# Loading four window positions with one register load, and two counts with another, in a graph layer with attention and experts

## The chip, the cores and the metric

The kernel runs on one core of a Trainium2 chip. The metric is the device time of one launch in microseconds (us). The engines named below are PE (TensorE, with PEld for its weight loads), DVE (VectorE), ACT (ScalarE), POOL (GpSimd) and SP (SyncE). A letter q behind a name (DVEq, PEldq) means the engine's sequencer: the part that executes register instructions, branches and semaphore waits and hands the others to the engine, in program order.

## The reference, cut to what matters

```python
xn = _layernorm(x)                       # 12500 nodes, 256 features
def _gcn_layer(x, W, b, edge_weight, edge_src, edge_dst):
    support = x @ W
    msgs = support[edge_src] * edge_weight[:, None]
    agg = jax.ops.segment_sum(msgs, edge_dst, num_segments=N_NODES)
    return agg + b
h = elu(_gcn_layer(xn, W1, b1, ...)); h = elu(_gcn_layer(h, W2, b2, ...))
x = x + h + mix(xn)                      # linear attention, 8 heads, and an MLP
x = x + ffn(_layernorm(x))               # 8 experts, each token to one of them
```

There are 212,500 edges, sorted by their target node. The change lies in the two segment sums; attention, routing and experts are the work around them.

## The kernel before, in words

**Turns.** Each graph layer is one call of `gather` and has 104 turns. A turn takes 2,048 edges, 16 chunks of 128. POOL fetches the source rows of each chunk from memory with one indirect DMA (line 446, into `rows`, two buffers). DVE builds for each chunk a selection matrix `sel` of 64 columns (line 398): in each edge's row the edge's weight stands in the column of its target node, counted from the lowest target of its group of four chunks. PE multiplies rows and selection, and so sums each group of four chunks into a window of 64 nodes (`sums`, line 390). A turn therefore has four windows, `g` = 0 to 3, each with a position of its own in the long table `agg` of all nodes.

**Positions and counts.** A table of 32-bit integers, `m.table`, has a row for each turn: four positions and two counts, `first` and `end`, all known only at run time. When a turn's windows do not hold all of its targets, `first < end`, and a loop runs further windows. DVE needs the four positions to address `agg` and the two counts for the branch; PE needs the counts for the same branch. A number comes from the table into a register of the engine's sequencer by a register load, in the trace a TENSOR_LOAD, and is then checked against its bounds by two register instructions (FUSED_REGOPS and SEQ_ASSERT).

**The end of a turn.** DVE loads the four positions, one at a time (line 480), waits until PE has finished all four windows (`summed`), adds the windows to `agg` (line 404), loads `first` (line 487) and `end` (line 488), takes the branch (line 490) and raises `turn_added` (line 505). PE, which has finished its other work of the turn by then or not, waits for `turn_added` before the first window of the next turn, since the additions read the same `sums` that it will write. POOL may fill a buffer of `rows` again when PE has begun the turn after the one that used it (`rows_used`).

**What else lies in a turn.** Layer 1 computes keys and values of the attention for 128 nodes in each turn, and from the eighth turn on the dense product of 128 nodes whose sums are complete. Layer 2 does the attention itself for 128 nodes and its MLP (`hidden_ps`, line 981, is the last work of PE in a turn), and from the eighth turn on the second dense product, residual, normalisation and router logits (`logits`, line 1260, is the last work of DVE ahead of the register loads). After `turn_added`, DVE begins the queries of the next turn (`q_min`, line 1017), layer 2 only.

The order of all of this is written out by hand on each engine, and engines meet at semaphores. `wait_apart` (line 67 waits, line 66 works out the value) is a wait as an instruction of its own. After the layers come routing, a scatter to the experts and the experts' products, which the change doesn't touch.

Of the kernel before, what the change touches and what calls it, by code (L numbers as in the profile page):

```python
# [13 lines left out]
N = 12500  # L14
# [4 lines left out]
TURN = 4  # L19
# [6 lines left out]
NP = NT * P  # L26
# [36 lines left out]
def wait_apart(engine, semaphore, value, passed):  # L63


    engine.wait_ge(semaphore, value)
    engine.sem_inc(passed, 1)
# [17 lines left out]

class Memory:
    pass


def two_by_two(engine, loops, body, peeled=1):  # L90

    for i in range(peeled):
        for u in range(2):
            body(i, u)
    with engine.Fori(peeled, loops) as i:
        for u in range(2):
            body(i, u)


def before_first(i, u, n):  # L100

    return isinstance(i, int) and 2 * i + u < n
# [234 lines left out]
def gather(nc, m, layer, source, mixer, denser):  # L337
# [4 lines left out]
    with ExitStack() as ctx:  # L342
# [53 lines left out]
        def selection(u):  # L396
            for k in range(SLOTS):
                last = nc.vector.tensor_scalar(sel[:, u, k, :], m.cols[:, :], rel_now[:, u, k:k + 1],  # L398
                                               wgt_now[:, u, k:k + 1], ALU.is_equal, ALU.mult)
            return last  # L400

        def add_window(g, at):
            window = m.agg[:, :, bass.ds(at, WIN)]
            return nc.vector.tensor_tensor(window, window, sums[:, g, :, :], ALU.add)  # L404

        with nc.Block(f"gather{layer}") as block:
            @block.sync
            def _(sp):
                for u in range(2):
                    sp.dma_start(idx[:, u, :], m.in_src[u]).then_inc(idx_loaded[u], 16)  # L410
                    mix.load(sp, u, u)
                mix.load_weights(sp)
                dense.load_weights(sp)

                def turn(i, u):
                    sp.wait_ge(rows_loaded[u][BANKS - 1], 16 * GROUP * SUB * i)
                    sp.dma_start(idx[:, u, :], m.in_src[bass.ds(2 * i + u, 1)].rearrange("o p c -> (o p) c")
                                 ).then_inc(idx_loaded[u], 16)
                    mix.free(sp, i - 1, u)
                    mix.load(sp, 2 * i + u, u)  # L420
                    mix.store(sp, i - 1, u)
                    dense.sp(sp, i - 1, u)

                for i in range(1, dense.peeled):
                    for u in range(2):
                        turn(i, u)
                with sp.Fori(dense.peeled, loops) as i:
                    for u in range(2):
                        turn(i, u)
                mix.load_past(sp)  # L430
                for u in range(2):
                    dense.sp(sp, loops - 1, u)
                mix.stored(sp)
                dense.sp_end(sp)

                sp.wait_ge(m.xe_zeroed, 16 * TURNS)
# [14 lines left out]
            @block.vector  # L451
            def _(dve):
                def take(t, u):

                    nc.vector.tensor_copy(rel_now[:, u, :], m.dst_rel[:, bass.ds(t * SLOTS, SLOTS)]
                                          ).then_inc(rel_ready, 1)
                    nc.vector.tensor_copy(wgt_now[:, u, :], m.wgt[:, bass.ds(t * SLOTS, SLOTS)]  # L457
                                          ).then_inc(rel_ready, 1)
                    dve.wait_ge(rel_ready, 2 * t + 2)
                    selection(u).then_inc(sel_ready, 1)  # L460

                nc.vector.memset(m.agg[:, :, :], 0.0).then_inc(agg_zeroed, 1)
                mix.dve_begin(dve)
                dense.dve_begin(dve)
                take(0, 0)
                dve.wait_ge(agg_zeroed, 1)

                def turn(i, u):
                    t = 2 * i + u
                    dense.dve(dve, i, u, 0)  # L470
                    mix.dve(dve, i, u, 0)
                    if not before_first(i, u, 1):
                        dve.wait_ge(summed, t)
                        dve.sem_inc(m.passed, 1)
                    take(t + 1, 1 - u)
                    mix.dve(dve, i, u, 1)
                    dense.dve(dve, i, u, 1)
                    mix.dve(dve, i, u, 2)
                    dense.dve(dve, i, u, 2)
                    low = [dve.value_load(m.table[0:1, bass.ds(t, 1), g], min_val=0, max_val=N - 1)  # L480
                           for g in range(TURN)]
                    wait_apart(dve, summed, t + 1, m.passed)
                    for g in range(TURN):
                        if g or not before_first(i, u, 1):
                            dve.wait_ge(added, t * TURN + g)
                        add_window(g, low[g]).then_inc(added, 1)
                    first = dve.value_load(m.table[0:1, bass.ds(t, 1), TURN], min_val=0, max_val=NP)
                    end = dve.value_load(m.table[0:1, bass.ds(t, 1), TURN + 1], min_val=0, max_val=NP)
                    wait_apart(dve, added, t * TURN + TURN, m.passed)
                    with dve.If(first < end):  # L490
                        with dve.Fori(first, end) as w:

                            nc.vector.tensor_scalar(rel_now[:, u, :], rel_now[:, u, :], float(-WIN), None,
                                                    ALU.add).then_inc(further_step, 1)
                            dve.wait_ge(further_step, further_steps * w + 1)
                            selection(u).then_inc(further_sel, 1)
                            dve.wait_ge(further_sum, w + 1)
                            for g in range(TURN):
                                at = low[g] + (w - first + 1) * WIN

                                inside = at <= SPARE
                                at = dve.snap(inside * at + (1 - inside) * SPARE).with_bounds(min_val=0, max_val=SPARE)
                                add_window(g, at).then_inc(further_step, 1)
                                wait_apart(dve, further_step, further_steps * w + g + 2, m.passed)
                    dve.sem_inc(turn_added, 1)  # L505
                    mix.dve(dve, i, u, 3)

                two_by_two(dve, loops, turn, dense.peeled)
                mix.dve_end(dve)
                dense.dve_end(dve)  # L510
# [17 lines left out]
            @block.tensor  # L528
            def _(pe):

                pe.sem_inc(rows_used[0], 1)
                mix.pe_begin(pe)
                dense.pe_begin(pe)

                def turn(i, u):
                    t = 2 * i + u
                    first = pe.value_load(m.table[0:1, bass.ds(t, 1), TURN], min_val=0, max_val=NP)
                    end = pe.value_load(m.table[0:1, bass.ds(t, 1), TURN + 1], min_val=0, max_val=NP)
                    mix.pe(pe, i, u, 0)
                    if not before_first(i, u, 1):  # L540
                        wait_apart(pe, turn_added, t, m.pe_passed)
                    wait_apart(pe, sel_ready, t + 1, m.pe_passed)
                    for g in range(TURN):
                        if g % SUB == 0:
                            pe.wait_ge(rows_loaded[u][g // SUB], 16 * GROUP * SUB * (i + 1))
                        last = window_products(g, u, rows_used[1 - u] if g == 0 else None)
                        if g < TURN - 1:
                            mix.pe(pe, i, u, 1 + g)
                        if g == TURN - 2:
                            dense.pe(pe, i, u)  # L550
                    last.then_inc(summed, 1)
                    with pe.If(first < end):
                        with pe.Fori(first, end) as w:
                            pe.wait_ge(further_sel, w + 1)
                            for g in range(TURN):
                                last = window_products(g, u, None)
                            last.then_inc(further_sum, 1)
                    mix.pe(pe, i, u, TURN)

                two_by_two(pe, loops, turn, dense.peeled)  # L560
                mix.pe_end(pe)
                dense.pe_end(pe)
# [1437 lines left out]
```

## Time and profile before

| | |
|---|---|
| time, median of 3 runs | 5452.69 us (5452.37 to 5460.34) |
| the profiled execution | 5457.28 us, span 5455.1 us |
| PE, PEld busy | 77%, 71% of the span |
| DVE busy | 49% |
| POOL busy | 63% |
| ACT busy | 15% |
| mean granted TensorE clock | 0.825 of full speed |

The profile is of one execution, and the rows below are from it; the span is the time from its first instruction to its last. Register loads, branches and waits don't count as busy. A view of waits tells for each instruction how long its engine sat idle ahead of it and what ended that; "issue" stands where the profile shows nothing that the engine waited for, as when its sequencer was at work on register instructions.

### The profile page before, as it was taken

How to read it: one execution, taken by the hardware profiler on the slowest of the kernel's cores; microseconds unless marked ns; L12 is line 12 of the kernel's file. 1: busy time of each engine (PE TensorE's matmuls, PEld its weight loads, DVE VectorE, ACT ScalarE, POOL GpSimd, SP SyncE). 2: the span in 40 equal slices, each digit the busy share in tenths (PEclk: the TensorE clock that was granted, in tenths of full speed). 3: DMA queues.
4: the chain of work that ended last, by engine and by line, in shares of the span. 5: the costliest groups of instructions: out<-in, count | busy, mean ns of one | idle time of the engine just before them, and what ended most of it. 6: DMA issues, size and time to landing. Idle time of an engine off the chain costs nothing. (4 is left out here: it accounts for less than half of the span.)

```text
span 5455.1 us, 91414 instructions
## 1 busy us (share of the span) xinstructions
PE 4213.9 (77%) x25266; PEld 3868.4 (71%) x25267; DVE 2655.7 (49%) x9578; ACT 827.1 (15%) x2507; POOL 3456.1 (63%) x3639
## 2 busy tenths in 40 slices
PE   0577777777777777599888888888888888059998
PEld 0566666666666666588888888888888887048887
DVE  7433333333333333456666666666666665224444
ACT  2001101110111101012222222222222222001111
POOL 0677777777777777577666666666666664532222
PEclk9777777777777777698888888888888888579999
DMA  7444444444444444344444444444444444532121
GB/s 217 135 127 132 131 132 129 132 130 132 129 132 132 130 132 129 94 120 142 135 133 133 135 133 133 135 134 133 134 134 135 134 134 120 156 132 66 67 72 63
DMA packets 409076, 693.82 MB, mean 127 GB/s; under 512 B 108237, under 2 KB 275661, under 8 KB 408893
## 3 DMA queue, kind: packets, MB, share of 16 engines
q0 software_dynamic: 177312, 488.43, 30.9%
q1 hardware_dynamic: 195765, 163.17, 10.0%
q10 hardware_dynamic: 35920, 41.25, 2.2%
q8 instruction: 40, 0.66, 0.0%
q14 instruction: 39, 0.32, 0.0%
HBM read 562.84 MB, written 129.68 MB: 127 GB/s over the span
## 5 line engine op out<-in xcount | busy, mean ns | idle before, releaser
L390 PEld LDWEIGHTS sums<-sel,rows 128*128 128x128 f32 x13312 | 1930.7, 226 | 890.5 <-issue 460.2
L390 PE MATMUL sums<-sel,rows 128*128 128x64 f32 x13312 | 1935.6, 309 | 797.3 <-DVEq L505 427.0
L446 POOL DMA_INDIRECT rows<-h,idx x1664 | 1590.6, 956 | 758.1 <-issue 546.1
L446 POOL DMA_INDIRECT rows<-xn,idx x1664 | 1582.9, 951 | 643.7 <-issue 635.2
L398 DVE TENSOR_SCALAR sel<-cols,rel_now,wgt_now 128x64 f32<-128x64 f32 x3360 | 782.4, 337 | 7.9 <-DVE wgt_now L457 0.2
L404 DVE TENSOR_TENSOR agg<-agg,sums 128x128 f32 x832 | 240.2, 289 | 740.2 <-issue 551.1
L944 PE MATMUL row_ps<-w,hidden 128*128 128x256 f32 x832 | 320.8, 556 | 3.2 <-ACT hidden L1106 3.2
L1805 PE MATMUL y_ps<-w,e_hidden 128*128 128x256 f32 x1248 | 287.1, 390 | 0.0
L1793 PE MATMUL e_hidden_ps<-tokens_t,w 128*128 128x256 f32 x1248 | 280.2, 382 | 4.7 <-DVE e_hidden L1862 3.9
L601 DVE TENSOR_TENSOR pre<-z,b_g 128x256 f32<-128x256 f32 x98 | 41.6, 425 | 492.4 <-PE z L596 492.4
L944 PEld LDWEIGHTS row_ps<-w,hidden 128*128 128x128 f32 x832 | 241.7, 305 | 50.5 <-ACT hidden L1106 3.4
L981 PE MATMUL hidden_ps<-xt,w 128*128 128x128 f32 x1664 | 266.6, 283 | 0.4
L1793 PEld LDWEIGHTS e_hidden_ps<-tokens_t,w 128*128 128x128 f32 x1248 | 238.1, 191 | 40.6 <-DVE e_hidden L1862 6.9
L1805 PEld LDWEIGHTS y_ps<-w,e_hidden 128*128 128x128 f32 x1248 | 242.5, 197 | 33.6
L1733 POOL DMA_INDIRECT out<-y_result,target_i x80 | 79.7, 996 | 294.0 <-DVE y_result L1847 274.0
L981 PE MATMUL hidden_ps<-msg_t,w 128*128 128x128 f32 x1664 | 255.0, 276 | 0.0
L981 PEld LDWEIGHTS hidden_ps<-xt,w 128*128 128x128 f32 x1664 | 221.5, 194 | 19.3 <-ACT msg_t L1102 19.3
L981 PEld LDWEIGHTS hidden_ps<-msg_t,w 128*128 128x128 f32 x1664 | 220.9, 193 | 0.0
L777 PE MATMUL kv_proj<-w_k,kv_xt 128*128 128x256 f32 x416 | 210.1, 661 | 0.0
L1782 PE MATMUL e_turn_ps<-ident,tokens 128*128 128x128 f32 x160 | 27.4, 299 | 190.9 <-DMA tokens<-xe 190.9
L1011 ACT ACTIVATE ln_var<-var 128x1 f32<-128x1 f32 x208 | 42.2, 203 | 860.8 <-DVE var L993 860.8
L777 PE MATMUL kv_proj<-w_v,kv_xt 128*128 128x256 f32 x416 | 171.5, 558 | 0.0
(211 smaller groups left out, 4667.2 us busy)
## 6 DMA issues: line engine op xcount, KB each, us to landing
xe<-zeros ACTq DMA_DIRECT2D x104, 258.0 KB, 4.1
rows<-xn,idx POOLq DMA_INDIRECT x1664
rows<-h,idx POOLq DMA_INDIRECT x1664
w<-in_ffn_w POOLq DMA_DIRECT2D x16, 1024.0 KB
tile<-xn SPq DMA_DIRECT2D x105, 128.0 KB
ln_rows<-in_x SPq DMA_DIRECT2D x52, 256.0 KB
xn<-ln_normed ACTq DMA_DIRECT2D x52, 256.0 KB, 4.3
kv_tile<-xn SPq DMA_DIRECT2D x104, 128.0 KB, 2.2
```

Source lines behind the costliest of these rows:

```text
L390: last = nc.tensor.matmul(sums[:, g, h, :], rows[:, u, k, h * P:(h + 1) * P], sel[:, u, k, :], start=(c == 0), stop=(c == GROUP - 1))
L398: last = nc.vector.tensor_scalar(sel[:, u, k, :], m.cols[:, :], rel_now[:, u, k:k + 1], wgt_now[:, u, k:k + 1], ALU.is_equal, ALU.mult)
L404: return nc.vector.tensor_tensor(window, window, sums[:, g, :, :], ALU.add)
L446: nc.gpsimd.indirect_dma_start(out=rows[:, u, k, :], out_offset=None, in_=source, in_offset=bass.IndirectOffsetOnAxis(ap=idx[:, u, k:k + 1 ...
L601: nc.vector.tensor_tensor(pre[:, :], z, b_g1[:, :], ALU.add).then_inc(pre_ready, 1)
L777: last = nc.tensor.matmul(proj[n][:, 0, :], xt[:, k, :], w[:, k, :], start=(k == 0), stop=(k == KD - 1))
L944: last = nc.tensor.matmul(row_ps[1], hidden[:, o, :], m.w_2[:, o, :], start=(o == 0), stop=(o == F1 // P - 1))
L981: last = nc.tensor.matmul(hidden_ps[:, o, :], m.w_1[:, k, o * P:(o + 1) * P], of, start=(k == 0), stop=(k == 2 * KD - 1))
L1011: nc.scalar.activation(ln_var[:, n, :], var[:, n, :], ACT.Ln).then_inc(log_ready[n], 1)
L1733: nc.gpsimd.indirect_dma_start(out=m.out, out_offset=bass.IndirectOffsetOnAxis(ap=target_i[:, tt:tt + 1], axis=0), in_=result[:, tt, :], i ...
L1793: last = nc.tensor.matmul(hidden_ps[f % HB], w1[u][:, k, f * P:(f + 1) * P], tokens_t[:, k, :], start=(k == 0), stop=(k == KD - 1))
L1805: last = nc.tensor.matmul(y_ps[tt], hidden[:, f, tt * P:(tt + 1) * P], w2[u][:, f, :], start=(f == 0), stop=(f == FC - 1))
```

## The change

On DVE one register load fetches the four positions of a turn and a second one the two counts, and both stand ahead of the wait for `summed`. On PE one load fetches the two counts, where two stood.

```diff
+def load_values(nc, engine, of, most):
+
+    return nc.values_load_multi_w_load_instructions(of, engines=(engine,), min_val=0, max_val=most)[1]
...
-                    low = [dve.value_load(m.table[0:1, bass.ds(t, 1), g], min_val=0, max_val=N - 1)
-                           for g in range(TURN)]
+                    low = load_values(nc, mybir.EngineType.DVE, m.table[0:1, bass.ds(t, 1), 0:TURN], N - 1)
+                    first, end = load_values(nc, mybir.EngineType.DVE, m.table[0:1, bass.ds(t, 1), TURN:TURN + 2], NP)
                     wait_apart(dve, summed, t + 1, m.passed)
                     for g in range(TURN):
                         if g or not before_first(i, u, 1):
                             dve.wait_ge(added, t * TURN + g)
                         add_window(g, low[g]).then_inc(added, 1)
-                    first = dve.value_load(m.table[0:1, bass.ds(t, 1), TURN], min_val=0, max_val=NP)
-                    end = dve.value_load(m.table[0:1, bass.ds(t, 1), TURN + 1], min_val=0, max_val=NP)
                     wait_apart(dve, added, t * TURN + TURN, m.passed)
                     with dve.If(first < end):
...
-                    first = pe.value_load(m.table[0:1, bass.ds(t, 1), TURN], min_val=0, max_val=NP)
-                    end = pe.value_load(m.table[0:1, bass.ds(t, 1), TURN + 1], min_val=0, max_val=NP)
+                    first, end = load_values(nc, mybir.EngineType.PE, m.table[0:1, bass.ds(t, 1), TURN:TURN + 2], NP)
```

DVE's program between the router logits and the first addition of a turn of layer 2, before (ISA rows are register instructions: the address of a word, and its two checks):

```order
L1260 TENSOR_TENSOR logits<-num_ps,gate_b 128x8
L480 ISA
L480 TENSOR_LOAD table
L480 ISA x3
L480 TENSOR_LOAD table
L480 ISA x3
L480 TENSOR_LOAD table
L480 ISA x3
L480 TENSOR_LOAD table
L480 ISA x2
```

The same place in the changed program, whose lines are numbered otherwise; line 92 is the new helper:

```order
L1262 TENSOR_TENSOR logits<-num_ps,gate_b 128x8
L92 ISA
L92 TENSOR_LOAD table
L92 ISA x9
L92 TENSOR_LOAD table
L92 ISA x4
L490 REGISTER_ALU
L409 ISA
L409 TENSOR_TENSOR agg<-agg,sums 128x2x64
```

Four loads have become two; the checks of the six values, two register instructions each, are all there, and those of the counts now stand ahead of the additions.

DVE's program at the end of the same turn, from the third addition on, before (the two counts):

```order
L404 TENSOR_TENSOR agg<-agg,sums 128x2x64
L485 REGISTER_ALU
L404 ISA
L404 TENSOR_TENSOR agg<-agg,sums 128x2x64
L487 ISA
L487 TENSOR_LOAD table
L487 ISA x2
```

The same place in the changed program:

```order
L409 TENSOR_TENSOR agg<-agg,sums 128x2x64
L490 REGISTER_ALU
L409 ISA
L409 TENSOR_TENSOR agg<-agg,sums 128x2x64
L66 REGISTER_ALU
L493 COMPARE_AND_BRANCH
```

Behind the last addition only the wait for it, the branch and `turn_added` are left.

PE's program from the last products of a turn to the first window of the next, layer 2, before:

```order
L981 MATMUL hidden_ps<-msg_t,w 128x128 x2
L95 UNCONDITIONAL_BRANCH
L95 ISA
L537 TENSOR_LOAD table
L537 ISA x2
L538 ISA
L538 TENSOR_LOAD table
L538 ISA x2
L66 REGISTER_ALU
L545 ISA
L390 MATMUL sums<-sel,rows 128x64 x8
```

The same place in the changed program:

```order
L983 MATMUL hidden_ps<-msg_t,w 128x128 x2
L100 UNCONDITIONAL_BRANCH
L100 ISA
L92 TENSOR_LOAD table
L92 ISA x4
L66 REGISTER_ALU
L547 ISA
L395 MATMUL sums<-sel,rows 128x64 x8
```

One of the two loads and one address are gone, and nothing has moved past anything else.

## Rows read from the trace of the kernel before

**Rows 1.** Gathers of both layers: duration in ns (min/median/max), first and last start in us
```profile
L446 POOL DMA_INDIRECT rows<-xn,idx x1664: 942/949/1103, 150.4 to 2248.3; - x185
L446 POOL DMA_INDIRECT rows<-h,idx x1664: 941/949/1201, 2281.4 to 4597.0; - x185
```

**Rows 2.** Instructions of line 505, `turn_added`: 95 turns of layer 1, then of layer 2
```profile
L505 DVEq EVENT_SEMAPHORE  x95: 21/21/21, 350.9 to 2242.1; - x95
...
L505 DVEq EVENT_SEMAPHORE  x95: 21/21/21, 2482.8 to 4596.9; - x95
```

**Rows 3.** Timeline of POOL in layer 2: start, us, instruction, [idle before, what ended it]
```profile
3218.21 0.94 POOL L446 DMA_INDIRECT rows<-h,idx  x1 [0.30 <-issue]
3219.46 0.95 POOL L446 DMA_INDIRECT rows<-h,idx  x1 [0.30 <-issue]
3220.71 0.94 POOL L446 DMA_INDIRECT rows<-h,idx  x1 [0.30 <-issue]
...
3227.84 0.95 POOL L446 DMA_INDIRECT rows<-h,idx  x1 [1.88 <-issue]
```

**Rows 4.** Waits of POOL, then PE, layer 1 (335 to 2243 us): total us, times, longest
```profile
POOL rows L446 <- PE sums L390: 7.6, 25, 0.3
...
PE sums L390 <- DMA rows<-xn,idx: 285.5, 103, 4.8
```

**Rows 5.** Waits of POOL, then PE, in layer 2 (2470 to 4600 and 4617 us)
```profile
POOL rows L446 <- PE sums L390: 175.2, 64, 3.4
...
PE sums L390 <- DVEq L505: 198.0, 92, 2.6
```

**Rows 6.** Waits of DVE in layer 2 (2470 to 4617 us)
```profile
DVE agg L404 <- issue: 312.4, 94, 3.6
DVE q_min L1017 <- issue: 169.9, 95, 2.4
DVE stats L989 <- PE row_ps L944: 99.4, 78, 2.0
```

**Rows 7.** Timeline of all engines around one turn's end in layer 2
```profile
3214.74 1.89 PE L390 MATMUL sums<-sel,rows 128*128 128x64 f32 x16
...
3216.69 0.15 DVE L1260 TENSOR_TENSOR logits<-num_ps,gate_b 128x8 f32 x1
...
3220.16 1.55 DVE L404 TENSOR_TENSOR agg<-agg,sums 128x128 f32 x4 [3.32 <-issue]
...
3220.99 0.61 PE L981 MATMUL hidden_ps<-msg_t,w 128*128 128x128 f32 x4
...
3223.78 2.67 PE L390 MATMUL sums<-sel,rows 128*128 128x64 f32 x16 [2.19 <-DVEq L505]
```

**Rows 8.** Line 480 in that turn: the four loads, their addresses and checks
```profile
L480 DVEq FUSED_REGOPS  x8: 57/127/190, 3216.6 to 3219.6; - x8
L480 DVEq TENSOR_LOAD <-table x4: 287/298/726, 3216.7 to 3219.2; - x4
L480 DVEq SEQ_ASSERT  x4: 23/23/33, 3217.3 to 3219.8; - x4
```

**Rows 9.** Line 480 in a turn of layer 1: the same
```profile
L480 DVEq FUSED_REGOPS  x8: 57/124/190, 1209.5 to 1212.0; - x8
L480 DVEq TENSOR_LOAD <-table x4: 288/294/298, 1209.6 to 1211.7; - x4
L480 DVEq SEQ_ASSERT  x4: 23/23/23, 1210.2 to 1212.3; - x4
```

**Rows 10.** Lines 487 (first row) and 488 behind the additions in that turn of layer 2
```profile
L487 DVEq FUSED_REGOPS  x2: 64/127/190, 3221.4 to 3221.9; - x2
...
L488 DVEq SEQ_ASSERT  x1: 23/23/23, 3222.8 to 3222.8; - x1
```

**Rows 11.** Line 505 in that turn, and a register instruction of line 66
```profile
L505 DVEq EVENT_SEMAPHORE  x1: 21/21/21, 3223.2 to 3223.2; - x1
...
L66 DVEq ALU_OP  x1: 40/40/40, 3222.9 to 3222.9; - x1
```

**Rows 12.** Two turns of layer 2: busy time (instructions) of each engine, PEclk, DMA, GB/s
```profile
3200.55:3223.75 23.20, 20.78 (x136) 19.32 (x136) 14.31 (x54) 4.74 (x16) 15.30 (x16) 0.85 0.43 130
3223.78:3245.40 21.62, 19.27 (x137) 18.15 (x138) 14.03 (x54) 4.75 (x16) 14.40 (x15) 0.92 0.44 128
```

**Rows 13.** Lines 537 and 538, PE's loads, at the turn's end in layer 2
```profile
L537 PEldq TENSOR_LOAD <-table x1: 293/293/293, 3220.0 to 3220.0; - x1
...
L538 PEldq SEQ_ASSERT  x1: 18/18/18, 3221.3 to 3221.3; - x1
```

## The prediction

> **What bounds the kernel now.** I first split the span into stages, then asked in each who waits for whom, and then followed one turn's end.
>
> The gathers give the stages: layer 1 runs from 150 to 2248 us, layer 2 from 2281 to 4597 us [rows 1]. The marks of `turn_added` give the mean turn: (2242.1 − 350.9)/94 = 20.12 us in layer 1 and (4596.9 − 2482.8)/94 = 22.49 us in layer 2 [rows 2]. POOL's own pace is a gather every 1.25 us [rows 3], and 16 of them make 20.0 to 20.1 us. So layer 1 runs at POOL's pace. The waits say the same: POOL's longest wait for PE there is 0.3 us, its ordinary gap, and PE waits 285 us for rows [rows 4].
>
> In layer 2 it is the other way round. POOL waits for PE, 175.2 us in 64 times, and PE waits for `turn_added`, 198.0 us in 92 times, 2.15 us each [rows 5]. DVE sits idle 3.32 us per turn ahead of the additions and 1.79 us behind them, both with "issue" as the reason, so its sequencer is at work [rows 6]. One turn shows the chain. PE's last window ends at 3216.63, DVE's logits start at 3216.69, the additions only at 3220.16; PE's last product ends at 3221.60, and its next window starts at 3223.78, 2.19 us later [rows 7]. The idle time ahead of the additions is the four loads, 3216.6 to 3219.8 [rows 8]. Behind them the two counts take 3221.4 to 3222.8 [rows 10], and `turn_added` comes at 3223.2 [rows 11]. So in layer 2 every register instruction of DVE from the logits to `turn_added` lies on the path that sets the turn. DVE's other idle time, 99.4 us for `row_ps` [rows 6], shows that PE sets part of the turn too, but both start from `turn_added`, so both shift with it.
>
> **What the change costs and saves.**
>
> One single load, where nothing disturbs it: four take 1209.5 to 1212.3, 0.70 us each [rows 9]. By the durations there this is an address (57 ns), the read (293 ns) and the check (190 and 23 ns), with four gaps of about 35 ns. With its gaps an address costs 0.09 us, a read 0.33 and a check 0.28.
>
> The new block ahead of the additions: two addresses (0.18), two reads of a first word (0.66) and six checks (1.69) make 2.53 us; the checks are all kept. To this come four further words, three in the first load and one in the second, at a price w that no row shows. Its lower bound is 0: the words come back together. Its upper bound is 0.25 us, a whole single read of 293 ns less the 40 ns of a register instruction that fetches nothing [rows 11]: each word is a trip of its own. I take w = 0.19, three quarters of the way. The nearest row is the single load, nearly all of whose time is the trip, and the rows show the sequencer's instructions one after the other, with no two reads of it under way at once. The Trainium skill, "Runtime: NRT & Kernel Launch", section "Instruction fetch mechanics", says that a register load costs about 200 ns per register even in bulk; that speaks against the wide load, no row here shows a load of several registers, and by it the gain would be some 4 us smaller than by my value.
>
> In layer 2 reads get disturbed: one of four took 726 ns in the turn shown [rows 8], 0.4 us more than any in the turn of layer 1 [rows 9]. I keep a delay d of 0.25 us in the new block, with bounds 0 and 0.45.
>
> So the additions start later by 2.53 + 4w + d − 3.2 = −0.67 + 0.76 + 0.25 = +0.34 us. What they gain behind: the counts go, 1.4 us, but the wait for the last addition, which the first 0.3 us of them covered (additions end at 3221.71 [rows 7], the counts start at 3221.4 [rows 10]), now shows. I take 1.15. Together `turn_added` comes 1.15 − 0.34 = 0.81 us earlier. With both bounds at their best it is 1.82, at their worst 0.37. PE has room for this: it is idle 2.15 us there, and is free up to 2.19 us before its start. Over 94 turns: 76 us.
>
> The granted clock: of two neighbouring turns one lasts 23.20 us at 0.85 and one 21.62 us at 0.92 of full speed [rows 12], so parts of each run at 1.2 GHz and the rest at 2.4 GHz. The lower clock in them stands behind PE's idle time: the first window after it takes 2.67 us for 16 products, that at the turn's end 1.89 [rows 7]. The mean of 22.49 makes (22.49 − 21.62)/1.58 = 55% long turns, 52 of 94. Less idle time should make fewer of them long; how many, no row shows. Bounds are none and all (82 us). I take a sixth, 9 turns, 14 us, since most of the idle time is left.
>
> Hidden parts. In layer 1 the same block gets shorter, but POOL's pace covers it; without that cover it would be worth about as much per turn as in layer 2. Only the last turn counts: 1 us. On PE the saved load lies at 3220.0 to 3221.3 [rows 13], under products that run to 3221.60: nothing; were it bare, some 0.3 us per turn. No DMA is added, removed or passed.
>
> **The sum.** 76 + 14 + 1 = 91 us off the profiled 5457.3 is 5366. That execution is 4.6 us above the median of the runs, so against the median I predict 5452.7 − 91 = **5362 us**. A measurement of this kernel tells 0.2%, 11 us, from no change.
>
> **Rivals.**
>
> *The further words are free* (w near 0). For it: six checks and two addresses are all that must remain, and the disturbed read shows that time passes in waiting, which several words could share. Against it: no row with two reads at once. The Trainium skill, "DMA: Bandwidth & Descriptors", section "Latency and other measured facts", gives `tensor_load` a floor of about 600 ns that unrolling by four amortizes, which is a price per instruction; the trace disagrees on its size, with 293 ns. Then `turn_added` comes 1.37 to 1.82 us earlier. At 1.6 that is 150 us, and PE's idle time falls to about 0.5 us, so more long turns become short, 15 us or more: 5288 us. It can't go far beyond: POOL's 20.05 us, with a late second gather now and then [rows 3], holds the turn at about 20.2, 2.3 us below now, 215 us in all, 5238.
>
> *Slower: every word is as slow as the disturbed read.* The wide load reads just where the 726 ns read stood. If each of the four further words took 726 − 40 = 0.69 us and the first two words 0.43 more each, the block would take 2.53 + 2.76 + 0.86 = 6.15 us, 2.95 more than before, and `turn_added` would come 1.8 us later: 169 us, 5622 us. It decides from w = 0.39 on (with d = 0.25): there 4w + d eats the 1.82. Against it: in the turn shown one read of four was slow, so the delay looks like a moment and not a rate.
>
> *Nothing measurable*: w between 0.36 and 0.42 cancels the gain to within 11 us. What speaks against another hold at PE's start: the rows of a turn are asked for a whole turn ahead, and PE waits for `turn_added` in 92 of the turns. That the load is not wide is excluded by the program, where one load stands for four.
>
> **How the numbers follow.** My forecast, w from 0.1 to 0.25: 0.55; its own range is 5320 to 5415. Words free or nearly so (5238 to 5320): 0.32. No difference: 0.07. Slower: 0.06. The range of 5260 to 5405 cuts the ends of the first two and leaves out the last two. Faster is 0.55 + 0.32 = 0.87.
>
> **What would show it right or wrong.** The duration of the load of four, about 0.86 us, and of two, about 0.48; near 0.3 for both is the first rival, over 1.5 and 0.8 the second. DVE's idle time ahead of the additions in layer 2 about 3.7 us, behind them about 0.6. PE's wait for `turn_added` about 1.3 us a turn. The mean turn of layer 2 about 21.5 us, that of layer 1 unchanged at 20.1, and POOL's wait for PE in layer 2 shorter but there. I would be wrong if the block's price is off, if PE's wait moves to another semaphore inside the turn instead of going, or if the share of long turns moves more than a sixth.

## The result, and the profile after

The changed kernel takes 5257.86 us (median of 4 runs, 5257.51 to 5262.5) against 5452.53 us before (median of 4, 5447.3 to 5460.34): a ratio of 0.9644, with a 95% interval of 0.9627 to 0.9661, or 194.7 us less. The forecast of 5362 us had the direction and the stage, and about half of the size. The profiled execution after takes 5257.51 us, its span 5255.6 (before 5455.1).

The first view is the page's busy shares in 40 slices of the span, in tenths, for POOL, and PE's granted clock in tenths of full speed, before and then after:

```profile
POOL 0677777777777777577666666666666664532222
PEclk9777777777777777698888888888888888579999
...
POOL 0577777777777777757777777777777774632222
PEclk9867777777777777778999999999999998589999
```

Before, POOL stood at 6 and the clock at 8 through layer 2; now both are a step higher there. So layer 2 has changed, and not only its waits: the clock has too.

The gathers after (line 446 is now 451; layer 1 stands first) answer to [rows 1]:

```profile
L451 POOL DMA_INDIRECT rows<-xn,idx x1664: 941/946/1092, 150.7 to 2243.1; - x185
L451 POOL DMA_INDIRECT rows<-h,idx x1664: 940/946/1201, 2276.4 to 4406.9; - x185
```

And the marks of `turn_added` (line 505 is now 508) to [rows 2]:

```profile
L508 DVEq EVENT_SEMAPHORE  x95: 21/21/21, 349.9 to 2235.9; - x95
...
L508 DVEq EVENT_SEMAPHORE  x95: 21/21/21, 2476.7 to 4404.8; - x95
```

The mean turn of layer 1 is (2235.9 − 349.9)/94 = 20.06 us, as good as unchanged. That of layer 2 is (4404.8 − 2476.7)/94 = 20.51 us, against 22.49. The 199.5 us that the span lost are therefore 186.0 in layer 2's turns (4596.9 − 2482.8 against 4404.8 − 2476.7); 5.0 in the earlier start of its gathers; 1.1 between the first gather and the first mark; and 7.4 behind the last mark. The last three are not shown to come from the change: over all the runs below, layer 2's gathers start anywhere from 2275.8 to 2282.0 us, and 851 to 860 us lie behind the last mark.

The waits of layer 2, DVE's, PE's and then POOL's, answer to [rows 5] and [rows 6] (total us, times, longest):

```profile
DVE agg L409 <- issue: 312.5, 95, 4.2
DVE q_min L1019 <- DVE agg L409: 47.3, 88, 0.8
DVE q_min L1019 <- issue: 3.6, 7, 0.5
...
PE sums L395 <- DVEq L508: 98.3, 84, 2.1
...
POOL rows L451 <- PE sums L395: 7.0, 23, 0.3
```

Ahead of the additions DVE is idle 312.5/95 = 3.29 us per turn, where it was 3.32; behind them (47.3 + 3.6)/95 = 0.54, where it was 1.79. Together that is 3.83 against 5.11: VectorE's chain from the logits to `turn_added` is 1.28 us shorter per turn, where I had forecast 0.81. POOL's wait for PE fell from 175.2 us to 7.0, so its gathers have little slack left.

What the clock did is read best on PE, since a turn is its busy time plus its idle time. The same stretch of layer 2, before and then after (length; busy us and instructions of PE, PEld, DVE, ACT, POOL; granted clock as a share of 2.4 GHz; DMA share; GB/s):

```profile
2500.00:4350.00 1850.00, 1654.19 (x11198) 1539.96 (x11197) 1156.37 (x4349) 389.98 (x1314) 1264.27 (x1322) 0.88 0.45 135
```

```profile
2500.00:4350.00 1850.00, 1664.69 (x12255) 1558.53 (x12254) 1269.14 (x4790) 415.08 (x1442) 1379.46 (x1448) 0.95 0.51 148
```

PE's waits in that stretch, before and then after:

```profile
PE sums L390 <- DVEq L505: 171.8, 80, 2.5
PE row_ps L969 <- ACT msg_t L1094: 19.9, 82, 0.2
```

```profile
PE sums L395 <- DVEq L508: 95.7, 81, 2.1
PE row_ps L971 <- ACT msg_t L1096: 66.4, 90, 0.9
PE hidden_ps L983 <- ACT msg_t L1104: 16.6, 58, 0.4
```

The 1850 us hold 1850/22.49 = 82.3 turns before and 1850/20.51 = 90.2 after. Per turn PE was busy 20.1 us and is busy 18.5 now, for the same 136 instructions, at a mean granted clock of 0.88 and 0.95. It waited 2.09 us for `turn_added` and waits 1.06. And it waited 0.24 us for ScalarE's copies inside the turn and waits 0.92, most likely because a faster PE gets to them sooner. So −1.65 − 1.03 + 0.68 makes the −2.0 of the turn: about half is the wait I counted on, and about half is a clock gain that I had put at a sixth of its possible size, less what the ScalarE waits take back.

### The profile page after: what moved, and what is told of

Its sections match the earlier page's. It is cut to its first block and busy times, and to the rows that moved or that the text cites. A ratio compares the mean times of both kernels' runs of the same rounds, so it can differ in the third digit from the quotient of the medians.

```text
span 5255.6 us, 89454 instructions
## 1 busy us (share of the span) xinstructions
PE 4074.3 (78%) x25266; PEld 3747.3 (71%) x25267; DVE 2650.4 (50%) x9578; ACT 814.5 (15%) x2507; POOL 3445.0 (66%) x3639
## 5 line engine op out<-in xcount | busy, mean ns | idle before, releaser
L395 PEld LDWEIGHTS sums<-sel,rows 128*128 128x128 f32 x13312 | 1888.7, 222 | 768.0 <-DMA rows<-xn,idx 440.8
L395 PE MATMUL sums<-sel,rows 128*128 128x64 f32 x13312 | 1894.5, 305 | 672.9 <-DMA rows<-xn,idx 354.6
L946 PE MATMUL row_ps<-w,hidden 128*128 128x256 f32 x832 | 223.6, 418 | 2.7 <-ACT hidden L1108 2.7
L795 DVE TENSOR_SCALAR k_min<-kv_proj 128x256 f32<-128x256 f32 x104 | 44.1, 424 | 302.3 <-PE kv_proj L779 302.3
L946 PEld LDWEIGHTS row_ps<-w,hidden 128*128 128x128 f32 x832 | 170.1, 215 | 26.1 <-ACT hidden L1108 2.9
L971 PE MATMUL row_ps<-w_m,msg_t 128*128 128x256 f32 x416 | 125.4, 426 | 71.2 <-ACT msg_t L1096 71.2
```

Of the source, the lines that this page charges most:

```text
L395: last = nc.tensor.matmul(sums[:, g, h, :], rows[:, u, k, h * P:(h + 1) * P], sel[:, u, k, :], start=(c == 0), stop=(c == GROUP - 1))
L795: nc.vector.tensor_scalar(k_min[:, :], proj[0][:, 0, :], 0.0, None, ALU.min).then_inc(k_min_ready, 1)
L946: last = nc.tensor.matmul(row_ps[1], hidden[:, o, :], m.w_2[:, o, :], start=(o == 0), stop=(o == F1 // P - 1))
L971: last = nc.tensor.matmul(row_ps[0], msg_t[:, k, :], m.w_m[:, k, :], start=(k == 0), stop=(k == KD - 1))
```

## The experiments

All were timed in three rounds against the kernel before; ratios are given with their 95% intervals. What each theory expected was written before the run. "Chain" below is DVE's idle time ahead of and behind the additions, per turn of layer 2.

### What a wide load costs, and why it costs two different amounts

The loads of line 92 on DVE in the changed kernel (duration in ns, min/median/max; one load of four and one of two per turn): an even turn of layer 1, the odd turn behind it, and an even turn of layer 2:

```profile
L92 DVEq TENSOR_LOAD <-table x2: 357/449/541, 1309.8 to 1311.4; - x2
...
L92 DVEq TENSOR_LOAD <-table x2: 529/750/972, 1327.7 to 1329.9; - x2
...
L92 DVEq TENSOR_LOAD <-table x2: 354/448/543, 3129.2 to 3130.8; - x2
```

The load of two takes 530 to 540 ns in all three, a single load 293: 0.24 us for the further word. The load of four takes 355 ns in even turns, as if its three further words cost 0.02 us each, and 972 in odd ones, 0.23 each. Neither price holds throughout. Two things differ between even and odd turns: they are two copies of the code in the loop's body, and a turn's row of the table has six words, 24 bytes, so that every second row starts 8 bytes past a multiple of 16, counted from the tensor's start (as all multiples below). Two kernels tell these apart. In the first the positions have a tensor of their own, with rows of 16 bytes:

```diff
-        m.table = sb("table", [1, TURNS, TURN + 2], I32)
+        m.places = sb("places", [1, TURNS, TURN], I32)
+        m.table = sb("table", [1, TURNS, 2], I32)
...
-                    low = load_values(nc, mybir.EngineType.DVE, m.table[0:1, bass.ds(t, 1), 0:TURN], N - 1)
+                    low = load_values(nc, mybir.EngineType.DVE, m.places[0:1, bass.ds(t, 1), :], N - 1)
```

> The positions in a tensor of their own, rows of 16 bytes, so that every load of four starts on a multiple of 16 bytes; in the changed kernel rows are 24 bytes apart and only those of even turns do. Theory of place: every load of four takes about 355 ns, in odd turns too (970 ns in the changed kernel), the chain of an odd turn gets 0.61 us shorter, both kinds of turn in layer 2 end near 19.6 to 20.1 us where the gathers (16 of 1.25 us) hold them, and the time is 5205 to 5230 us. Rival, the two copies of the loop's body (even and odd turns are written out one behind the other) make the difference: 355 and 970 ns stay, 5258 us.

In the second the same rows start two words later, so that each lies 8 bytes past a multiple of 16:

```diff
+        places = sb("places", [1, TURNS * TURN + 2], I32)
+        m.places = places[0:1, 2:TURNS * TURN + 2].rearrange("o (t g) -> o t g", g=TURN)
```

> As the one before, but the positions' tensor begins 8 bytes later, so that no load of four starts on a multiple of 16 bytes. Theory of place: 970 ns in all turns, the chain of even turns 0.61 us longer than in the changed kernel, a mean turn of 20.8 to 21.1 us in layer 2 and 5285 to 5320 us. Rival, the loop's copies: 355 and 970 ns as in the changed kernel, 5258 us.

Measured: 5233.62 us (0.96, 0.9584 to 0.9616) and 5338.62 us (0.9781, 0.9765 to 0.9798). The loads of the first kernel, of four from `places` and of two from `table`, in part of layer 1 and in layer 2, and those of the second in the same stretches:

```profile
L92 DVEq TENSOR_LOAD <-places x17: 340/343/347, 1309.5 to 1630.3; - x17
L92 DVEq TENSOR_LOAD <-table x17: 528/532/542, 1311.1 to 1631.9; - x17
...
L92 DVEq TENSOR_LOAD <-places x95: 340/344/636, 2477.6 to 4370.4; - x95
L92 DVEq TENSOR_LOAD <-table x95: 527/731/989, 2479.1 to 4372.2; - x95
```

```profile
L92 DVEq TENSOR_LOAD <-places x17: 959/965/973, 1309.8 to 1632.8; - x17
L92 DVEq TENSOR_LOAD <-table x17: 523/535/543, 1312.0 to 1635.0; - x17
...
L92 DVEq TENSOR_LOAD <-places x91: 961/1328/1715, 2479.3 to 4388.7; - x91
L92 DVEq TENSOR_LOAD <-table x90: 520/536/770, 2481.4 to 4368.8; - x90
```

Both copies of the code take the short time in the first kernel and the long one in the second, so the place of the words decides, and not the copy. Four words that start on a multiple of 16 bytes come for 0.05 us more than one word; 8 bytes off, each further word costs 0.22 us. Lying inside one group of 16 bytes is not enough, though: the two counts do so in every turn, in these kernels (rows of 8 bytes) as in the changed one, and still take 523 to 543 ns undisturbed.

The rows of layer 2 also show where the disturbance in [rows 8] strikes. In the second kernel it is the load of four, with a median 0.36 us above that of layer 1, while the load of two keeps its 0.54. In the first kernel the load of four keeps its time and the load of two behind it goes from a median of 532 ns to 731. So a short load doesn't remove the disturbance; the next read can meet it. Summed over a turn's reads, layer 2 takes 0.45 us more than layer 1 before the change, 0.16 in the changed kernel, 0.19 in the first of these two and 0.38 in the second (means by the traces). The second kernel was slower than I expected, 5285 to 5320 us, for that reason: its chain is 328.1/88 + 46.8/88 = 4.26 us and its mean turn 21.2.

The first kernel, with the next one, is the fastest of the study; it stopped some 4 us above the range that the theory of place had given. Its chain is about 3.5 us, its mean turn (4375.5 − 2482.7)/94 = 20.14 us, and what PE waits for there has changed:

```profile
PE sums L395 <- DMA rows<-h,idx: 50.2, 58, 1.6
PE sums L395 <- DVEq L508: 46.4, 49, 1.2
```

In half of the turns the rows come last now, so POOL's gathers, at 20.06 us a turn in layer 1, hold layer 2 as well. If so, a further cut of the chain is worth nothing. The next kernel is the same without the bounds checks of the four positions, by the prices of [rows 9] some 4 × 0.28 = 1.1 us of the chain that is left:

```diff
+                    low = nc.values_load_multi_w_load_instructions(
+                        m.places[0:1, bass.ds(t, 1), :], engines=(mybir.EngineType.DVE,), min_val=0, max_val=N - 1,
+                        skip_runtime_bounds_check_because="positions are target nodes, which are below N")[1]
```

> As the kernel with positions in a tensor of their own, without the bounds checks of the four positions: 1.1 us less on the chain of each turn. Theory that the gathers now hold layer 2 (16 of 1.25 us): mean turn 20.05 to 20.1 us, 5220 to 5235 us, PE's waits go over to the rows. Theory that VectorE's chain still sets it: 19.0 to 19.4 us a turn, 5130 to 5165 us.

Measured: 5235.25 us (0.96, 0.9584 to 0.9616), the same as with the checks. PE waits for rows in nearly every turn, and for nothing of DVE's chain (its mean turn is 20.18 us):

```profile
PE sums L395 <- DMA rows<-h,idx: 83.2, 87, 2.3
```

### What the move is worth, and the part on PE

The changed kernel with the load of two moved back behind the additions:

```diff
                     low = load_values(nc, mybir.EngineType.DVE, m.table[0:1, bass.ds(t, 1), 0:TURN], N - 1)
-                    first, end = load_values(nc, mybir.EngineType.DVE, m.table[0:1, bass.ds(t, 1), TURN:TURN + 2], NP)
...
+                    first, end = load_values(nc, mybir.EngineType.DVE, m.table[0:1, bass.ds(t, 1), TURN:TURN + 2], NP)
                     wait_apart(dve, added, t * TURN + TURN, m.passed)
```

> The changed kernel with its load of two counts moved back behind the additions. Theory that only the number of trips counts: the 1.2 us of this block move from ahead of the additions to behind them, where the last addition covers 0.3 us of it, so turn_added comes 0.1 to 0.3 us earlier than in the changed kernel, 5235 to 5260 us. Rival, that the gain comes from taking the counts off the stretch behind the additions: 1.1 us more per turn, about 5360 us.

And six single loads, all ahead of the additions, so that only the move is left on DVE:

```diff
-                    low = load_values(nc, mybir.EngineType.DVE, m.table[0:1, bass.ds(t, 1), 0:TURN], N - 1)
-                    first, end = load_values(nc, mybir.EngineType.DVE, m.table[0:1, bass.ds(t, 1), TURN:TURN + 2], NP)
+                    low = [dve.value_load(m.table[0:1, bass.ds(t, 1), g], min_val=0, max_val=N - 1)
+                           for g in range(TURN)]
+                    first = dve.value_load(m.table[0:1, bass.ds(t, 1), TURN], min_val=0, max_val=NP)
+                    end = dve.value_load(m.table[0:1, bass.ds(t, 1), TURN + 1], min_val=0, max_val=NP)
```

> Six loads of one word, all ahead of the additions: the move alone, without wide loads on VectorE. Theory that only the number of trips counts: the block ahead gets 1.4 us longer, 1.2 us go behind, and turn_added comes about 0.2 us later than before the change, 5455 to 5480 us. Rival, that the move makes the gain: 5340 to 5360 us.

Measured: 5251.56 us (0.9634, 0.9618 to 0.965) and 5475.87 us (1.0042, 1.0026 to 1.0059). The waits of DVE with the load of two behind, and with six loads ahead:

```profile
DVE agg L409 <- issue: 181.7, 85, 3.2
DVE q_min L1019 <- issue: 144.7, 93, 1.6
```

```profile
DVE agg L409 <- issue: 395.0, 84, 5.0
...
DVE q_min L1021 <- DVE agg L409: 45.0, 84, 0.8
```

With the counts behind, the chain is 2.14 + 1.56 = 3.70 us, against 3.83 with them ahead; with six single loads ahead it is 4.70 + 0.54 = 5.24, against 5.11 before. Both say the same: the move ahead lengthens the chain by 0.13 us. It takes two counts out from behind the additions, where their first 0.3 us were covered, and puts them where nothing covers them. The whole gain is in the wide loads.

The load of the two counts on PE alone, in the kernel before:

```diff
-                    first = pe.value_load(m.table[0:1, bass.ds(t, 1), TURN], min_val=0, max_val=NP)
-                    end = pe.value_load(m.table[0:1, bass.ds(t, 1), TURN + 1], min_val=0, max_val=NP)
+                    first, end = nc.values_load_multi_w_load_instructions(m.table[0:1, bass.ds(t, 1), TURN:TURN + 2], engines=(mybir.EngineType.PE,), min_val=0, max_val=NP)[1]
```

> The kernel before with PE's two loads of a count merged into one, nothing else. Theory: it lies under PE's last products, no difference, 5447 to 5460 us. Rival, that PE's sequencer comes late to its wait: up to 0.2 us per turn, 5435 us.

Measured: 5454.55 us, 1.0004 (0.9994 to 1.0014). That part is worth nothing.

### What a microsecond of chain is worth

If only the wait counts, 1.28 us of chain is worth 120 us and not 186. To see the slope, one unused single load with its check, some 0.70 us, was added to the changed kernel behind the load of two:

```diff
+                    dve.value_load(m.table[0:1, bass.ds(t, 1), TURN], min_val=0, max_val=NP)
```

> The changed kernel with one more load of one word (and its check) ahead of the additions, whose value is not used: 0.70 us more on the chain of each turn. Theory that the chain alone sets the turn: 94 turns of 0.70 us, 66 us, 5324 us. Theory that a longer chain also leaves PE idle longer and so brings back turns at the lower granted clock: about 1.55 us of turn for each us of chain (as the runs so far: before 22.49 us at 5.11 us of idle DVE around the additions, changed 20.51 at 3.83), 100 us, 5350 to 5370 us.

Measured: 5501.1 us (1.0092, 1.0076 to 1.0109), 243 us above the changed kernel and far above either theory. DVE's idle time behind the additions shows something that neither theory had:

```profile
DVE q_min L1042 <- issue: 137.6, 44, 3.7
```

The line of the loop's branch back, on DVE's sequencer in one of these turns, and the page's row of instruction fetches (packets, MB, share), here and then in the changed kernel:

```profile
L100 DVEq COMPARE_BRANCH  x1: 66/66/66, 3145.3 to 3145.3; - x1
L100 DVEq FUSED_REGOPS  x1: 63/63/63, 3148.8 to 3148.8; - x1
```

```profile
q14 instruction: 264, 2.16, 0.1%
...
q14 instruction: 38, 0.31, 0.0%
```

About every second turn, which is each pass of layer 2's loop, DVE's branch back takes 3.5 us (3145.3 to 3148.8; in the changed kernel 0.3, from 3114.7 to 3115.0), and the instruction queue moved 264 packets where the changed kernel's has 38. The Trainium skill, "Runtime: NRT & Kernel Launch", section "Instruction fetch mechanics", says that a taken branch to a target outside the instructions held at hand waits for a fetch of it; the trace agrees, with 3.5 us for one. Why this kernel's loop has it and the others' not is not settled, but the next kernel shows that it hangs on where the code lies. The same load was put only into the loop's two copies of the turn, and not into the two turns ahead of the loop:

```diff
+                    if not isinstance(i, int):
+                        dve.value_load(m.table[0:1, bass.ds(t, 1), TURN], min_val=0, max_val=NP)
```

> The changed kernel with one more load of one word ahead of the additions, but only in the loops and not in the turns written out ahead of them, so that the loop of layer 2 begins elsewhere in VectorE's program than in the run with the load everywhere, where the branch back took 3.5 us and instruction fetches went from 38 to 264 packets. Theory that this stall belongs to the loop's place in the program: it is gone, fetches near 38 packets, and the time is that of 0.70 us more chain per turn: 5320 to 5330 us if the chain counts once, 5350 to 5370 us with the lower granted clock that idle time brings. Rival, that the stall comes from one load more in the loop: 5480 to 5505 us again.

Measured: 5395.32 us (0.9895, 0.9878 to 0.9911), with 38 packets again. Its waits on DVE and PE in layer 2:

```profile
DVE agg L409 <- issue: 360.0, 86, 4.9
DVE q_min L1021 <- DVE agg L409: 47.0, 87, 0.7
...
PE sums L395 <- DVEq L510: 148.7, 80, 3.0
```

The chain is 4.19 + 0.54 = 4.73 us, 0.90 more than in the changed kernel and not 0.70, and the turn is (4361.2 − 2481.3)/86 = 21.86 us, 1.35 more. So this run, too, lies above both forecasts; a part of that is that the load cost more than its undisturbed 0.70, the rest is the slope. Its forecasts were 5320 to 5330 and 5350 to 5370 us. Put in order, with the mean turn by the marks of `turn_added` and the granted clock of 2500 to 4350 us:

| kernel | chain, us a turn | mean turn, us | clock |
|---|---|---|---|
| six single loads ahead | 5.24 | 22.66 | 0.88 |
| before | 5.11 | 22.49 | 0.88 |
| one more load, in the loop | 4.73 | 21.86 | 0.90 |
| positions 8 bytes off | 4.26 | 21.20 | 0.92 |
| changed | 3.83 | 20.51 | 0.95 |
| counts behind | 3.70 | 20.42 | 0.95 |
| positions apart | about 3.5 | 20.14 | 0.97 |

From 5.24 down to 3.83, 1.41 us of chain are worth 2.15 us of turn: 1.5 for one. Below that the gathers flatten it. The clock rises all along. It doesn't follow from PE's waits alone: the kernel without the checks, which is not in the table because its chain no longer sets the turn, has 0.93, less than the 0.97 of the kernel with them, at the same time; what decides that is open. The last question is whether the clock is a cause. It was raised without touching the chain: in the kernel before, PE was given six products at each turn's end in layer 2, whose result nobody reads; in the changed kernel, three.

```diff
+            for _ in range(6):
+                nc.tensor.matmul(row_ps[0], m.ident[:, :], m.zeros[:, 0:D], start=True, stop=True)
```

> The kernel before with six products of 128x128 by 128x256, whose result nobody reads, behind PE's last products of a turn in layer 2: PE is busy where it was idle for 2.15 us, and VectorE's chain is as it was. Theory that the idle time costs granted clock: the stretches at 1.2 GHz get fewer, the long turns of 23.2 us become turns of about 21.6, 5365 to 5400 us. Rival, that only the chain counts: no gain, 5453 us, or more where the products run past turn_added at the lower clock (up to 1 us in a turn, 5540 us).

> The changed kernel with three products of 128x128 by 128x256, whose result nobody reads, behind PE's last products of a turn in layer 2. VectorE's chain is as in the changed kernel. Theory that what is left of the lower granted clock in layer 2 (turns of 25 us among turns of 19.6 and 20.7) comes from PE's idle time: those turns get fewer and the time is 5220 to 5240 us. Rival, that PE's idle time is too short there to matter: 5258 us.

Measured: 5372.99 us (0.9862, 0.9845 to 0.988) and 5247.45 us (5233.39 to 5261.4; 0.962, 0.9592 to 0.9647). The stretch of 2500 to 4350 us in the kernel before with six products, and in the changed one with three:

```profile
2500.00:4350.00 1850.00, 1748.29 (x12733) 1623.70 (x12732) 1205.35 (x4557) 392.53 (x1376) 1318.43 (x1383) 0.99 0.48 141
```

```profile
2500.00:4350.00 1850.00, 1729.20 (x12874) 1615.90 (x12873) 1276.57 (x4817) 414.02 (x1455) 1386.38 (x1456) 0.98 0.51 148
```

The added products over the same stretch (line 985 in the first, 987 in the second: count, busy us, mean ns of one record; a product has two records):

```profile
L985 PE MATMUL row_ps<-zeros,ident 128*128 128x256 f32 x1032 | 237.0, 379 | 0.0
...
L987 PE MATMUL row_ps<-zeros,ident 128*128 128x256 f32 x540 | 131.5, 380 | 0.0
```

DVE's waits in the first of them, and the longest of PE's:

```profile
DVE agg L404 <- issue: 305.7, 93, 3.6
DVE q_min L1019 <- issue: 167.5, 94, 2.1
...
PE row_ps L969 <- ACT msg_t L1096: 72.3, 86, 0.9
PE hidden_ps L981 <- ACT msg_t L1104: 22.3, 74, 0.4
```

In the first the chain is as long as ever, 305.7/93 + 167.5/94 = 5.07 us, and yet the turn falls to 21.53, by 0.96 us, with the clock at 0.99: work for PE, added to a kernel, made it 79 us faster. So the idle time does cost clock, and the clock is worth about a microsecond a turn. It is at least that, since the added products take 237.0/85.9 = 2.76 us of each turn where the wait that they fill was 2.09, and PE has no wait for `turn_added` left there. PE's other work takes 17.6 us of a turn where it took 20.1. In the changed kernel three products raise the clock to 0.98, but the time is not told from that without them (5220 to 5240 us was expected if the clock still had something to give, 5258 if not); its turn of 20.40 us is close to the gathers' pace. The two filled kernels can't be set against each other to split chain from clock: PE waits for the chain in neither, and the 1.13 us between their turns is about what the added products differ by, 2.76 against 1.45 us.

## Why the prediction was right or wrong

**The stage and the path: right.** Layer 2 had 186.0 of the 199.5 us, on the path that was named: DVE's register instructions, `turn_added`, PE's next window. Layer 1 stayed at POOL's pace. PE's own wide load gave nothing, alone as well. PE's wait went down and did not move to another semaphore at the turn's start. A part of it did move inside the turn, which the prediction had named as a sign of being wrong: the waits for ScalarE grew by 0.68 us a turn. POOL's wait for PE got shorter, as forecast, but it all but went.

**The price of a further word, w = 0.19: the mean a little high, the form wrong.** I reasoned that each word is a trip of its own, or that all come back together, and took one price. Both happen: 0.02 us in the load of four when it starts on a multiple of 16 bytes, 0.23 when it starts 8 bytes off, and 0.24 in the load of two wherever it starts. The Trainium skill, "Runtime: NRT & Kernel Launch", section "Instruction fetch mechanics", gives about 200 ns per register even in bulk; the trace agrees for the load of two (0.24) and the load of four off the multiple (0.23), and not for the load of four on it (0.02). The four further words cost (3 × 0.02 + 3 × 0.23)/2 + 0.24 = 0.61 us on average, where 4w was 0.76.

**The disturbance, d = 0.25: too high.** Ahead of the additions DVE is idle 3.29 us, where 3.66 was forecast. The words make 0.15 of these 0.37, and d, which measured 0.16, makes 0.09; the rest is not accounted for. What the forecast of d rested on was one turn with one slow read; the mean before the change was 0.45 a turn, so its fall to 0.16 is part of the gain. Why it fell is open, since the kernels with shorter and longer loads show 0.19 and 0.38. Behind the additions 0.54 remain, where 0.64 was forecast. Together the chain is 1.28 us shorter and not 0.81: 120 us, where the sum had 76. This term was too small by 44 us.

**The clock, 14 us: the step that failed most.** "I take a sixth, 9 turns" rested on most of the idle time being left. PE's wait was halved, from 2.09 to 1.06 us a turn, and the clock went from 0.88 to 0.95, more than half of the way to the 0.99 of the filled kernel, and not a sixth. That kernel, whose chain is that of before, shows at least 0.96 us a turn at stake, 90 us; the bound of 82 us that the text had worked out was itself too low, since it took a turn at 0.92 of full speed for the best. Of the measured turn the clock has 0.70 us if a microsecond of chain counts as one (1.98 − 1.28), or 0.97 by PE's own account (1.65 less busy, 0.68 more waiting for ScalarE): 66 to 91 us, where the sum had 14. This split is an estimate. Chain and clock together are 186 against 90: two terms were too small, the clock by at least 52 us and the chain by the rest, and no row stood behind the sixth. The range reached to 5260, and the time fell 2 us below it.

**The rivals.** "The further words are free" had the nearer time, 5288 us, but not for its reason: half of the loads of four and all loads of two are not free. Its 150 us of chain were too many and its 15 us of clock too few, so that the nearness is luck. It was right on the limit, though: it put layer 2's floor at 20.2 us a turn, and the kernels that reached it stand at 20.14 and 20.18. "Slower" needed w above 0.39; the slowest load of four measured, 1911 ns in the kernel with the counts behind, is 0.54 per further word, but the median in layer 2 of the kernel with its positions 8 bytes off is 0.35. That the disturbed read is "a moment and not a rate" was right in that one read meets it, and wrong in that it comes in most turns: in the kernel before, the second of the four reads has a median of 686 ns in layer 2.

**Where the gain was put.** The working had the additions start 0.34 us later and credited 1.15 to the counts gone from behind them. The sum of the two holds. But read as a plan it points at the wrong edit: the move ahead costs 0.13 us, and merging the loads gives all.

## What to carry to other kernels

A register load of four words should start on a multiple of 16 bytes: here that alone, with the positions in a tensor of their own, made 24 us on top of the change. Don't expect the same of two words. Where PE waits a moment in every turn, price the wait by the turn and not by the wait: look at the granted clock there, and fill the gap with idle products to see what the clock is worth; here a microsecond of chain was worth 1.5. And work out the next floor before pricing a gain: here the gathers, at 20.1 us a turn, were reached, and then even leaving checks out gave nothing.

## What the hardware showed that I had not expected

- A register load of four words takes 340 to 347 ns where each row starts on a multiple of 16 bytes from the tensor's start, and 959 to 973 when the start is shifted by 8, both undisturbed; one word takes 293, and two take 523 to 543, more than four on the multiple, although they lie inside one group of 16 bytes in every turn.
- A loop's branch back can take 3.5 us where it otherwise takes 0.3, with 264 instruction packets instead of 38, and went back when the turns ahead of the loop were left one load shorter.
- Six products of PE that nobody reads raised the granted clock in layer 2 from 0.88 to 0.99 and took 79 us off.
